# Three two-tile blocks and one single tile take their FFN input mixing on VectorE instead of in folded weights, with new step orders on five engines

## What was changed

`REST` loses the folded form of F1 for the first block of the first sequence, of F1 and F2 for the first block of the second sequence, and of F2 for the single tile behind that. Only the last tile keeps it. TensorE's list has 13 `fill` steps where it had 8: three early, two in the causal stage, and eight behind the last product of all, where one was; the three that stood between the first quads (`fill:3`, `fill:4`) and near quad 11 (`fill:5`) are gone from there. All lists but SyncE's are reordered. The `FILL` table, products that belong to named steps, is as before. These steps change engine: `xt:F1.0`, `relu:F1.0`, `relu:F1.1`, `cq:0` and `pt:0.0` go from ScalarE to VectorE; `sq:F1.1`, `cv:0`, `relu:F2.1` and `sq:F2.2` go from VectorE to ScalarE; `add:F2.0` goes from VectorE to GpSimd. ScalarE's `c_score:0.0` (the exponentials of the first causal tile) moves behind the last quad.

```diff
-REST = [(0, 0, 2, ("F1",)), (0, 2, 2, ()), (1, 0, 2, ("F1", "F2")), (1, 2, 1, ("F2",)), (1, 3, 1, ("F1", "F2"))]
+REST = [(0, 0, 2, ()), (0, 2, 2, ()), (1, 0, 2, ()), (1, 2, 1, ()), (1, 3, 1, ("F1", "F2"))]
...
 TENSOR_ORDER = """
-pre_norm:0 pre_xn:0 pre_norm:1 pre_turn:0 pre_xn:1 pre_proj:0 pre_sel:0 pre_turn:1 fill:0 fill:1 fill:2 pre_proj:1
-pair:0.0 pair:0.1 pre_v:0 pre_sel:1 pre_n2:0 pre_sel:2 pre_sel:3 pre_long:0 pair:1.0 pair:1.1 c_form fill:3 pre_turn:2
-pair:2.0 pre_len:0 pair:2.1 fill:4 pre_proj:2 pair:3.0 pair:3.1 pre_v:1 pv:0.0 pair:4.0 pair:4.1 pv:0.1 pv:1.0 pv:1.1
-pv:2.0 pair:5.0 pair:5.1 pv:2.1 pv:3.0 pair:6.0 pv:3.1 pair:6.1 pv:4.0 store:0 pair:7.0 pv:4.1 evac:0 pv:5.0 pair:7.1
-pv:5.1 pv:6.0 pair:8.0 pair:8.1 pv:6.1 pv:7.0 pv:7.1 pair:9.0 evac:1 comb:0 pair:9.1 pre_n2:1 pair:10.0 pair:10.1
-pv:8.0 pv:8.1 pair:11.0 pv:9.0 pair:11.1 fill:5 pre_long:1 comb:1 pair:12.0 pv:9.1 pair:12.1 pv:10.0 pv:10.1 pair:13.0
-pair:13.1 pv:11.0 pv:11.1 pair:14.0 pv:12.0 evac:2 pair:14.1 comb:2 pair:15.0 pre_len:1 pv:12.1 pair:15.1 pv:13.0
-pv:13.1 pair:16.0 pair:16.1 pv:14.0 pv:14.1 f_turn:F1.0 pair:17.0 evac:3 pv:15.0 pv:15.1 pair:17.1 pair:18.0 f_k:F1.0
-pair:18.1 f_r:F1.0 pair:19.0 pv:16.0 pv:16.1 pair:19.1 pair:20.0 evac:4 pv:17.0 pv:17.1 pv:18.0 pv:18.1 pair:20.1
-pair:21.0 comb:3 f_v:F1.0 pair:21.1 pv:19.0 pv:19.1 pv:20.0 store:1 pair:22.0 pair:22.1 store:2 pv:20.1 pv:21.0 pv:21.1
-pair:23.0 comb:4 c_turn:0 pair:23.1 pv:22.0 pv:22.1 pair:24.0 pair:24.1 pv:23.0 evac:5 pv:23.1 pair:25.0 c_q:0 c_v:0
-f_turn:F1.1 pair:25.1 pair:26.0 pv:24.0 pv:24.1 pair:26.1 pv:25.0 pair:27.0 comb:5 f_r:F1.1 f_k:F1.1 pair:27.1
-pair:28.0 pv:25.1 pv:26.0 pv:26.1 pv:27.0 store:3 pv:27.1 pair:28.1 pair:29.0 f_turn:F1.2 c_score:0.0 f_v:F1.1 f_k:F1.2
-pair:29.1 store:4 pair:30.0 f_r:F1.2 comb:6 f_v:F1.2 pair:30.1 pair:31.0 pv:28.0 pv:28.1 pair:31.1 pv:29.0 pv:29.1
-evac:6 pv:30.0 pv:30.1 pv:31.0 pv:31.1 c_turn:1 c_score:0.1 c_pturn:0.0 c_turn:2 comb:7 c_q:1 c_v:1 c_q:2 c_v:2
-c_score:1.2 c_pturn:0.1 c_score:1.3 fill:6 c_pv:0.0 evac:7 f_turn:F1.3 c_pv:0.1 c_pturn:1.2 c_score:2.0 f_turn:F1.4
-c_score:2.1 f_k:F1.3 f_r:F1.3 f_k:F1.4 c_pturn:1.3 f_v:F1.3 f_r:F1.4 f_v:F1.4 c_pv:1.2 c_pturn:2.0 c_pturn:2.1 c_pv:1.3
-c_pv:2.0 c_turn:3 c_pv:2.1 f_turn:F2.0 c_q:3 c_v:3 c_turn:4 c_score:3.2 c_q:4 c_v:4 f_k:F2.0 c_score:4.3 f_turn:F2.1
-c_pturn:3.2 f_r:F2.0 f_v:F2.0 c_pv:3.2 c_pturn:4.3 f_k:F2.1 f_r:F2.1 f_turn:F2.2 c_pv:4.3 f_k:F2.2 f_turn:F2.3 f_r:F2.2
-f_k:F2.3 f_turn:F2.4 f_v:F2.1 f_v:F2.2 f_k:F2.4 f_r:F2.3 f_v:F2.3 f_r:F2.4 f_v:F2.4 fill:7
+pre_norm:0 pre_xn:0 pre_norm:1 pre_turn:0 pre_xn:1 pre_proj:0 fill:0 pre_turn:1 pre_sel:0 fill:1 fill:2 pre_proj:1
+pair:0.0 pair:0.1 pre_v:0 pre_sel:1 pre_sel:2 pre_n2:0 pair:1.0 pair:1.1 pre_turn:2 pre_long:0 c_form pair:2.0
+pre_len:0 pair:2.1 pre_sel:3 pre_proj:2 pair:3.0 pair:3.1 pre_v:1 pv:0.0 pair:4.0 pair:4.1 evac:0 pv:0.1 store:0 pv:1.0
+pv:1.1 pv:2.0 store:1 pair:5.0 pair:5.1 pv:2.1 pv:3.0 pv:3.1 pair:6.0 pv:4.0 pair:6.1 pv:4.1 pair:7.0 pv:5.0 pv:5.1
+pv:6.0 pair:7.1 pair:8.0 pre_n2:1 comb:0 pair:8.1 pv:6.1 pair:9.0 pv:7.0 pair:9.1 pv:7.1 pair:10.0 pv:8.0 pair:10.1
+pv:8.1 pair:11.0 pre_long:1 evac:1 comb:1 pair:11.1 pv:9.0 pair:12.0 pv:9.1 pair:12.1 pv:10.0 pv:10.1 pre_len:1
+pair:13.0 pair:13.1 pv:11.0 pv:11.1 pair:14.0 pv:12.0 pv:12.1 pair:14.1 pv:13.0 pv:13.1 pair:15.0 pair:15.1 pv:14.0
+evac:2 pv:14.1 pair:16.0 f_turn:F1.0 comb:2 pair:16.1 pv:15.0 pair:17.0 pv:15.1 pair:17.1 evac:3 pv:16.0 pv:16.1
+pair:18.0 pair:18.1 f_k:F1.0 comb:3 pair:19.0 pv:17.0 pair:19.1 pv:17.1 pair:20.0 pv:18.0 pair:20.1 pv:18.1 pair:21.0
+pv:19.0 pv:19.1 pair:21.1 store:2 pv:20.0 pv:20.1 evac:4 pair:22.0 pair:22.1 comb:4 f_v:F1.0 pair:23.0 f_r:F1.0
+f_turn:F1.1 pv:21.0 pair:23.1 pair:24.0 evac:5 pv:21.1 pv:22.0 pair:24.1 pv:22.1 pv:23.0 pv:23.1 pair:25.0 pair:25.1
+f_k:F1.1 comb:5 c_turn:0 f_r:F1.1 pair:26.0 pair:26.1 pv:24.0 pv:24.1 pv:25.0 pv:25.1 pair:27.0 pair:27.1 pv:26.0
+pv:26.1 f_v:F1.1 f_turn:F1.2 pair:28.0 pair:28.1 pv:27.0 pv:27.1 pair:29.0 evac:6 c_v:0 f_k:F1.2 c_q:0 pair:29.1
+pair:30.0 f_r:F1.2 comb:6 c_score:0.0 f_v:F1.2 pair:30.1 pair:31.0 pv:28.0 pv:28.1 pv:29.0 pair:31.1 pv:29.1 pv:30.0
+pv:30.1 pv:31.0 pv:31.1 c_pturn:0.0 c_turn:1 c_score:0.1 fill:3 comb:7 c_q:1 c_v:1 c_turn:2 c_pv:0.0 c_score:1.2 c_q:2
+c_pturn:0.1 c_score:1.3 c_v:2 fill:4 f_turn:F1.3 c_pv:0.1 c_pturn:1.2 c_score:2.0 f_turn:F1.4 c_score:2.1 f_k:F1.3
+f_r:F1.3 f_k:F1.4 c_pturn:1.3 evac:7 f_v:F1.3 f_r:F1.4 f_v:F1.4 c_pv:1.2 c_pturn:2.0 c_pturn:2.1 f_turn:F2.0 store:3
+c_pv:1.3 c_turn:3 c_pv:2.0 c_pv:2.1 c_q:3 c_v:3 c_turn:4 c_score:3.2 c_q:4 c_v:4 f_r:F2.0 c_score:4.3 c_pturn:3.2
+f_k:F2.0 f_turn:F2.1 c_pv:3.2 f_turn:F2.2 c_pturn:4.3 f_v:F2.0 f_k:F2.1 c_pv:4.3 f_k:F2.2 f_r:F2.1 f_turn:F2.3 f_r:F2.2
+f_v:F2.1 f_v:F2.2 f_turn:F2.4 f_k:F2.3 f_r:F2.3 f_k:F2.4 f_v:F2.3 f_r:F2.4 f_v:F2.4 store:4 fill:5 fill:6 fill:7 fill:8
+fill:9 fill:10 fill:11 fill:12
...
 VECTOR_ORDER = """
...
-comb_add:0 comb:1 comb_total:1 comb_rec:1 comb_ctx:1 pre_dot:1 comb_add:1 evac:2 f_norm:F1.0 comb:2 f_aggr:F1.0
-comb_total:2 pre_len:1 f_xn:F1.0 pre_bits:1 comb_rec:2 comb_ctx:2 evac:3 sq:F1.0 comb_add:2 comb:3 f_v:F1.0
-comb_total:3 add:F1.0 evac:4 c_norm:0 comb_rec:3 c_aggr:0 c_xn:0 comb_ctx:3 comb_add:3 f_norm:F1.1 cx:0 comb:4
-f_aggr:F1.1 comb_total:4 comb_rec:4 f_xn:F1.1 evac:5 cv:0 xt:F1.1 comb_ctx:4 c_bias:0 f_step:F1.1 comb_add:4 f_mix:F1.1
-comb:5 comb_total:5 comb_rec:5 comb_ctx:5 comb_add:5 f_norm:F1.2 f_aggr:F1.2 sq:F1.1 f_xn:F1.2 xt:F1.2 c_score:0.0
-evac:6 f_v:F1.1 relu:F1.2 add:F1.1 sq:F1.2 c_norm:1 f_v:F1.2 comb:6 c_rec:0.0 c_aggr:1 comb_total:6 add:F1.2 c_norm:2
-comb_rec:6 c_aggr:2 comb_ctx:6 c_xn:1 comb_add:6 c_xn:2 evac:7 c_score:0.1 comb:7 comb_total:7 comb_rec:7 comb_ctx:7
-c_bias:1 comb_add:7 c_rec:0.1 f_norm:F1.3 f_norm:F1.4 f_aggr:F1.3 c_score:1.2 f_aggr:F1.4 f_xn:F1.3 c_score:1.3
-f_xn:F1.4 f_step:F1.3 c_pv:0.0 f_mix:F1.3 c_bias:2 c_pv:0.1 c_rec:1.2 c_score:2.0 c_score:2.1 c_rec:1.3 f_norm:F2.0
-f_v:F1.3 f_aggr:F2.0 add:F1.3 c_rec:2.0 c_norm:3 f_v:F1.4 c_aggr:3 c_rec:2.1 c_pv:1.2 f_xn:F2.0 add:F1.4 c_xn:3
-c_norm:4 c_pv:1.3 c_aggr:4 c_pv:2.0 f_norm:F2.1 c_xn:4 c_pv:2.1 f_aggr:F2.1 f_step:F2.0 c_bias:3 f_mix:F2.0 c_score:3.2
-f_xn:F2.1 f_norm:F2.2 c_bias:4 c_score:4.3 c_rec:3.2 f_aggr:F2.2 f_step:F2.1 f_mix:F2.1 f_xn:F2.2 c_pv:3.2 f_norm:F2.3
-f_aggr:F2.3 c_rec:4.3 relu:F2.1 f_v:F2.0 f_xn:F2.3 c_pv:4.3 f_norm:F2.4 f_aggr:F2.4 f_xn:F2.4 add:F2.0 sq:F2.2 f_v:F2.1
-add:F2.1 f_v:F2.2 add:F2.2 f_v:F2.3 add:F2.3 f_v:F2.4 add:F2.4
...
+comb_add:0 comb:1 comb_total:1 pre_len:1 comb_rec:1 pre_bits:1 comb_ctx:1 comb_add:1 f_norm:F1.0 f_aggr:F1.0 evac:2
+f_xn:F1.0 xt:F1.0 f_step:F1.0 comb:2 comb_total:2 comb_rec:2 f_mix:F1.0 comb_ctx:2 comb_add:2 evac:3 comb:3
+comb_total:3 relu:F1.0 comb_rec:3 sq:F1.0 comb_ctx:3 comb_add:3 evac:4 f_norm:F1.1 f_aggr:F1.1 f_xn:F1.1 comb:4 xt:F1.1
+f_step:F1.1 f_v:F1.0 add:F1.0 c_norm:0 comb_total:4 comb_rec:4 c_aggr:0 f_mix:F1.1 evac:5 c_xn:0 comb_ctx:4 relu:F1.1
+comb_add:4 comb:5 comb_total:5 comb_rec:5 comb_ctx:5 comb_add:5 f_norm:F1.2 f_aggr:F1.2 f_xn:F1.2 cx:0 f_v:F1.1 xt:F1.2
+add:F1.1 f_step:F1.2 f_mix:F1.2 c_norm:1 evac:6 relu:F1.2 sq:F1.2 cq:0 comb:6 comb_total:6 c_aggr:1 f_v:F1.2 c_bias:0
+add:F1.2 c_score:0.0 c_norm:2 comb_rec:6 comb_ctx:6 c_xn:1 c_aggr:2 comb_add:6 c_xn:2 c_rec:0.0 evac:7 pt:0.0
+c_score:0.1 comb:7 c_rec:0.1 comb_total:7 comb_rec:7 c_bias:1 comb_ctx:7 c_pv:0.0 comb_add:7 f_norm:F1.3 f_norm:F1.4
+f_aggr:F1.3 c_score:1.2 f_aggr:F1.4 f_xn:F1.3 c_score:1.3 f_xn:F1.4 f_step:F1.3 c_pv:0.1 f_mix:F1.3 c_bias:2
+f_norm:F2.0 c_score:2.0 f_aggr:F2.0 c_score:2.1 f_v:F1.3 c_rec:1.2 add:F1.3 f_xn:F2.0 c_norm:3 c_rec:1.3 c_aggr:3
+c_rec:2.0 f_v:F1.4 c_pv:1.2 c_rec:2.1 add:F1.4 c_xn:3 c_norm:4 f_step:F2.0 c_aggr:4 c_pv:1.3 c_pv:2.0 f_norm:F2.1
+c_xn:4 f_aggr:F2.1 f_mix:F2.0 c_bias:3 c_pv:2.1 c_score:3.2 f_norm:F2.2 f_xn:F2.1 c_bias:4 c_rec:3.2 f_aggr:F2.2
+c_score:4.3 f_xn:F2.2 f_step:F2.1 c_pv:3.2 f_mix:F2.1 f_norm:F2.3 f_step:F2.2 c_rec:4.3 f_aggr:F2.3 f_mix:F2.2 c_pv:4.3
+f_xn:F2.3 f_norm:F2.4 f_aggr:F2.4 f_v:F2.0 f_step:F2.3 f_xn:F2.4 f_mix:F2.3 f_v:F2.1 add:F2.1 f_v:F2.2 add:F2.2
+f_v:F2.3 add:F2.3 f_v:F2.4 add:F2.4
...
 SCALAR_ORDER = """
...
-pair:16.0 pair:16.1 pair:17.0 xt:F1.0 pair:17.1 pair:18.0 pair:18.1 pair:19.0 f_r:F1.0 pair:19.1 pair:20.0 relu:F1.0
-pair:20.1 pair:21.0 pair:21.1 pair:22.0 pair:22.1 pair:23.0 pair:23.1 pair:24.0 pair:24.1 pair:25.0 cq:0 pair:25.1
-pair:26.0 pair:26.1 pair:27.0 pair:27.1 relu:F1.1 f_r:F1.1 pair:28.0 pair:28.1 pair:29.0 pair:29.1 pair:30.0 f_r:F1.2
-c_score:0.0 pair:30.1 pair:31.0 pair:31.1 cx:1 cx:2 pt:0.0 cq:1 cv:1 c_score:0.1 pt:0.1 cq:2 cv:2 c_score:1.2 xt:F1.3
-c_score:1.3 xt:F1.4 pt:1.2 relu:F1.3 sq:F1.3 c_score:2.0 relu:F1.4 f_r:F1.3 sq:F1.4 pt:1.3 f_r:F1.4 c_score:2.1 pt:2.0
-pt:2.1 cx:3 xt:F2.0 cq:3 cv:3 cx:4 cq:4 cv:4 relu:F2.0 c_score:3.2 sq:F2.0 pt:3.2 xt:F2.1 c_score:4.3 f_r:F2.0 pt:4.3
```

(31 more changed lines are left out.)

## The computation

```python
def ffn(x, W_r, W_k, W_v, mu_r, mu_k):
    x_prev = jnp.concatenate([jnp.zeros((B, 1, C), x.dtype), x[:, :-1, :]], axis=1)
    xr = mu_r * x + (1.0 - mu_r) * x_prev
    xk = mu_k * x + (1.0 - mu_k) * x_prev
    r = jax.nn.sigmoid(jnp.einsum('btc,dc->btd', xr, W_r))
    k = jnp.einsum('btc,dc->btd', xk, W_k)
    k_act = jnp.square(jax.nn.relu(k))
    return r * jnp.einsum('btc,dc->btd', k_act, W_v)

x = x + hash_attention(layernorm(x), ...)   # 16 heads of 8, softmax over 512 keys
x = x + ffn(layernorm(x), ...)              # F1
x = x + causal_attention(layernorm(x), ...) # 1 head of 128
x = x + ffn(layernorm(x), ...)              # F2, the same weights as F1
```

## The kernel as it stood

| | before |
|---|---|
| median of 3 runs | 120.38 us (119.66 to 121.02) |
| profiled execution, its own time | 120.24 us |
| its span, slowest core (all cores 117.3 to 118.4) | 118.4 us |
| PE busy | 110.0 us (93%) |
| ACT busy | 89.0 us (75%) |
| DVE busy | 79.2 us (67%) |
| POOL busy | 24.9 us (21%) |

### Profiler output for the unedited kernel

One profiled execution on the slowest core, in us unless ns is written; L12 is line 12 of the kernel. 1 busy time (PEld: TensorE's weight loads), 2 busy tenths in 40 slices (PEclk: granted clock), 3 DMA queues, 4 the chain that ended last, 5 costly groups with the idle time before them and its releaser, 6 DMA issues.

```text
span 118.4 us, 3211 instructions; the slowest of 8 cores (117.3 to 118.4 us)
## 1 busy us (share of the span) xinstructions
PE 110.0 (93%) x1128; PEld 64.5 (54%) x1133; DVE 79.2 (67%) x328; ACT 89.0 (75%) x153; POOL 24.9 (21%) x39
## 2 busy tenths in 40 slices
PE   5999999899999999999999989999999899999960
PEld 2325854443463434454554536475596798588950
DVE  2654899902009866950478895596889999989670
ACT  4224999799999999899989888969567784664630
POOL 4263300900000002320001800200504343241100
PEclk9999999999999999999999999999999999999999
DMA  2672622055810000000000000000000000000131
GB/s 71 165 163 97 218 51 50 22 200 124 179 57 3 6 0 6 0 0 0 6 0 8 0 0 0 6 0 0 6 0 0 3 0 8 0 0 0 47 117 30
DMA packets 4851, 4.85 MB, mean 41 GB/s; under 512 B 480, under 2 KB 4576, under 8 KB 4832
## 3 DMA queue, kind: packets, MB, share of 16 engines
q1 hardware_dynamic: 4832, 4.62, 14.1%
HBM read 2.78 MB, written 1.84 MB: 39 GB/s over the span
## 4 chain that ended last, share of the span: by engine, by line
PE 59%; DVE 9%; issue 6%; ACT 6%; POOL 2%; DVEq 0%; POOLq 0%
PE banks L785 17%; PE banks L766 10%; ACT e_buf L1029 5%; PE banks L889 4%; PE banks L874 4%; PE banks L678 3%; PE banks L837 3%; PE banks L798 3%; PE banks L811 2%; PE banks L881 2%; POOL rstd L599 2%; DVE xn L606 2%; PE banks L812 2%; PE banks L827 1%; PE banks L828 1%
## 5 line engine op out<-in xcount | busy, mean ns | idle before, releaser
L1029 ACT ACTIVATE e_buf<-banks 128x1024 f32<-128x1024 f32 x64 | 61.4, 1033 | 5.5 <-PE banks L766 5.1
L785 PE MATMUL banks<-e_buf,v_aug 128*32 128x256 f32 x512 | 33.6, 384 | 0.3 <-ACT e_buf L1029 0.3
L599 POOL TENSOR_TENSOR rstd<-mean_var,minus_half 128x2 f32<-128x2 f32 (+2 forms) x18 | 12.5, 694 | 75.2 <-DVE mean_var L1061 75.1
L766 PE MATMUL banks<-q,k 32*128 32x256 f16 x256 | 20.8, 273 | 0.8 <-ACT e_buf L1029 0.3
L785 PEld LDWEIGHTS banks<-e_buf,v_aug 128*32 128x32 f32 x512 | 13.7, 109 | 12.5 <-issue 5.3
L766 PEld LDWEIGHTS banks<-q,k 32*128 32x128 f16 x256 | 6.6, 92 | 18.0 <-ACT e_buf L1029 10.8
L606 DVE TENSOR_SCALAR xn<-x_all,mean_var,rstd 128x128 f32<-128x128 f32 x32 | 11.5, 397 | 3.9 <-POOL rstd L599 3.8
L1212 DVE COPY u_sb<-banks 128x512 f32<-128x512 f32 x8 | 5.5, 686 | 5.9 <-PE banks L785 5.9
L1054 DVE BATCH_NORM_STATS2 stats<-x_all 128x6 f32<-128x128 f32 x32 | 7.8, 284 | 1.2 <-DMA x_all<-x 1.0
L678 PE MATMUL banks<-ident,xn 128*128 128x128 f32 x32 | 7.3, 303 | 1.3 <-DVE xn L606 1.1
L678 PEld LDWEIGHTS banks<-ident,xn 128*128 128x128 f32 x32 | 4.0, 149 | 4.6 <-issue 3.4
(11 more groups left out here) (149 smaller groups left out, 185.0 us busy)
## 6 DMA issues: line engine op xcount, KB each, us to landing
k<-halves_dram SPq DMA_DIRECT2D x5, 128.0 KB, 3.2
q<-halves_dram SPq DMA_DIRECT2D x5, 128.0 KB, 3.9
halves_dram<-hi SPq DMA_DIRECT2D x2, 256.0 KB, 2.4
halves_dram<-lo SPq DMA_DIRECT2D x2, 256.0 KB, 2.6
rest_in<-w_rest SPq DMA_DIRECT2D x1, 448.5 KB, 6.8
out<-x_all SPq DMA_DIRECT2D x3, 128.0 KB, 1.8
x_all<-x SPq DMA_DIRECT2D x2, 128.0 KB, 2.7
x_all<-x SPq DMA_DIRECT2D x1, 256.0 KB, 6.2
```

The source lines that it names most:

```text
L599: nc.gpsimd.tensor_tensor(rstd[:, N.i, b, tiles], mean_var[:, N.i, b, tiles, 1], minus_half[:, 0:len(ts)], ALU.pow).then_inc(N.pow_ready, 1)
L766: last = nc.tensor.matmul(s_buf[pair][:, h, r * u.width:(r + 1) * u.width], k16[own, u.b, q, (kt0 + r) * P:(kt0 + r + 1) * P], q16[own, u. ...
L785: last = nc.tensor.matmul(to[32 * h:32 * h + 32, at * u.width:(at + 1) * u.width], v_aug[:, u.b, kt, q * HQ + h, :], e_buf[:, n % E_BUFS, ...
L1029: nc.scalar.activation(e_buf[:, n % E_BUFS, 2 * pair:2 * pair + 2, :], s_buf[pair], ACT.Exp, scale=SCALE_A / SPLIT ** 2).then_inc(HA.exp_d ...
```

## Measured

Run time went down by 0.74%.

| | before | after |
|---|---|---|
| median of 20 runs each (lowest) | 120.51 us (119.66) | 119.69 us (119.04) |
| ratio to before | | 0.9926, 95% interval 0.9901 to 0.995 |
| profiled execution, its own time | 120.24 us | 120.23 us |
| its span, slowest core | 118.4 us | 118.3 us |
| median of its eight cores | 117.85 us | 117.05 us |

A forecast was written before the change was run, and what follows sets the result against it. TensorE was taken to bound the kernel where the change acts. Gains of 1.3 us inside the hash attention and 0.3 us behind it, with end products free, took 1.6 us off 120.38 us: 118.8 us, range 117.2 to 120.8 us.

The forecast's parts named there:

- TensorE's saving, 3.0 us: Unfolded products free TensorE: 1.7 us for two F1 blocks inside the hash attention, 1.3 us for F2's block and tile behind.
- Inside the hash attention, 1.3 of 1.7 us counted: F1 blocks: VectorE has room for the mixing and ScalarE loses small steps, so 1.3 of TensorE's 1.7 us is gained.
- Behind it, 0.3 of 1.3 us counted: Behind the hash attention: nearly full VectorE takes on 2.3 us, hands off about 1.2; only 0.3 of 1.3 us is gained.
- The way to the other side: Behind the hash attention VectorE becomes the limit: 1.1 us net plus a 1.3 us mixing chain, about 121.3 us; no own chance.
- The end products "cost nothing": At the kernel's end: the eight zero products run beside the last additions and stores and cost nothing.

## Looking back

### Why the range held and the gain was half of the forecast

- **The forecast:** 118.8 us, 1.6 us less, with 0.57 for a gain of over 1%. Measured were 0.9 us less (ratio 0.9926, 0.9901 to 0.995), at 119.69 us. The direction and the range (117.2 to 120.8 us) held; the gain was about half of what was said, and the outcome, within 1%, had been given a chance of 0.25.
- **Main cause.** Dropping the folded weights gives 1.8 us per core: with the folds put back under the new orders, the exponentials of the hash attention took 0.9 us longer and so did the stretch from them to the last addition. The new orders cost about 1 us by themselves: with the folds put back under them the kernel took 1.0063 of the time before (1.003 to 1.0096), which is 0.8 us, and the stretches of its profile are 1.1 us longer, 0.2 us in the exponentials, 0.4 us from them to the last addition, and 0.5 us behind that addition. The last part, about half, is the work of seven more zero products behind the last product. The prediction had no term for what the orders cost. What is left is the 0.9 us measured (0.6 to 1.2); the stretches of the two profiled executions give 0.5 us of it (the one behind the last addition is 0.2 us longer than with the folds put back), and the rest lies ahead of the first exponential, where single cores differ by over 1 us.
- **TensorE's saving, 3.0 us:** right as a sum over the list. A folded k product of a two-tile block was two products of 0.43 us on the chain of waits, and one of 0.43 us is left; the kernel has 1116 products where it has 1138 with the folds put back. TensorE's busy time fell by less, from 109.7 to 107.5 us on core 1.
- **Inside the hash attention, 1.3 of 1.7 us counted:** too much. With the folds put back the exponentials take 71.8 us from first to last, without them 70.9 us: 0.9 us. I took VectorE's room there (19.71 of 30 us busy before) as a sign that its mixing would hold up nothing. But TensorE's one longer wait for VectorE between 50 and 83 us grew from 0.2 to 0.6 us on every core, which is half of the 0.8 us missing; where the other half went is open.
- **Behind it, 0.3 of 1.3 us counted:** too little. The stretch from the last exponential to the last addition is 30.9 us with the folds and 30.0 us without, 0.9 us. I took VectorE's busy share (9.22 of 10 us) as a wall. It is 9.36 us after, and yet TensorE waits only 0.4 us for VectorE there. Here a full engine did not hold up another one, since its list had the results ready ahead of their use. By luck the two misses nearly cancel, 1.6 counted and 1.8 measured.
- **The way to the other side was real.** I named VectorE's mixing chains, waited out by TensorE, as what could turn the sign, at about 121.3 us (its own terms, 1.1 and 1.3 us added and 1.6 us taken off, give 121.2). With mixing on VectorE put into the old lists, TensorE waited 4.3 us for the mixed inputs, the granted clock fell behind those waits, and the kernel took 1.029 of the time before (1.0189 to 1.039), 3.5 us more. The new orders avoid it: under them nothing waited for the mixed inputs, as `f_step` and `f_mix` stand well ahead of `f_k`, with other work between them. They also move ten steps to other engines, and no run took the two apart.
- **The end products "cost nothing":** the term that was put at nothing, and wrongly. The time from the last addition to the end rose from 3.7 to 4.4 us (mean of eight cores). With one product instead of eight it was 3.5 us. With eight in the kernel before it rose to 4.2 us and the kernel took 1.010 of its time (1.0047 to 1.0153), all else being equal. Of the eight kernels profiled, the four with eight end products had 4.2 to 4.4 us there and the four with one had 3.5 to 3.8 us. The products do end beside the stores, 1.0 us behind the last addition and 3.4 us ahead of the end, as I had it; being idle otherwise did not make TensorE free.
- **How they cost it is only partly shown.** The last store lands later: 3.7 us from issue with eight products, 2.9 us with one (mean of eight cores). In the traces one 16 KB transfer of instructions starts 0.6 to 2.2 us behind the last addition with eight products, in the middle of the last store, and from 0.2 us ahead of it to 0.4 us behind it with one. The Trainium skill, "DMA: Bandwidth & Descriptors", section "Queues, rings and completion order", says that each of the 16 engines goes round its queues packet by packet; the later landings agree with such sharing, but no run here moved that transfer alone, so the mechanism is argued. With one end product and the two early ones back, the transfer started as early, and the last store still took 3.3 us, so its place is at most part of the cause. The landing itself is 0.7 us ahead of the end with eight products and 0.5 us with one; that 0.2 us adds to it.
- **The clock.** The prediction had no term for it. With two zero products less between the first quads, TensorE has only products of 1 to 256 columns from 14 to 17.4 us, and on some cores the granted clock fell from 1.00 to 0.50 for 3.4 us at about 17 us (16 of 144 cores, and 16 of 80 with the folds put back; 0 of 40 with the two products back). In the profiled execution the exponentials of such a core took 71.4 us instead of 70.9, though ScalarE stood idle for 1.4 us between 19 and 21 us. The Trainium skill, "TensorE: Matmul & The Clock Gate", section "Terms", prices a throttled time at (1 - K/N) of it, where K/N is the granted share, here 0.50; for this stretch that would be an estimate of 1.7 us. The trace differs with 0.5 us. A core that kept its clock has 0.7 us of idle time on TensorE just behind that place (20 to 22 us), so part of the loss can be made up; that this is the whole reason is not shown. Even the 0.5 us is loose, as cores that kept their clock took up to 71.3 us in other executions. That the dips moved the slowest core is not shown (117.8 us on average with and without them).
- **With both mended,** two products early and one at the end, the kernel took 0.9844 of the time before (0.9809 to 0.9879), 1.9 us less. So the forecast 1.6 us was there to be had, and the choice of zero products hid about 1.0 us of it. The mean core gained 1.3 us of the 1.9; most of the rest is that the slowest of the eight lay nearer to it.

### What to carry to other kernels

Work moved off the engine that sets the pace pays only with an order in which the receiving engine starts it well ahead of its use: the same move gained 1.8 us with such an order and lost 3.5 us without. Before calling an engine's high busy share a wall, look at who waits for it. Work that follows the last result is not free because its engine is idle: measure the time from the last result to the end, on every core. The slowest core of one profiled execution can hide a gain; compare stretches of all cores.

### What the runs showed of the hardware

- Seven more products of a zero tile (1.9 us of TensorE for eight) that end 3.4 us before the kernel does cost 0.5 to 0.9 us, in two kernels with different orders.
- The granted clock fell on some cores and not on others of the same execution, with the same list. In the profiled execution of the kernel after, core 3 fell from 1.00 to 0.50 at 17 us, and core 4, which began its exponentials at 11.6 us as core 3 did, kept 1.00. With two more zero products there, no core of 40 fell.
- Issuing a store of 64 or 128 KB took SyncE 0.33 to 0.35 us as a rule, and up to 1.8 us on five of eight cores of the kernel before, which put the last store's issue 1.7 to 1.8 us late on four of them. It occurred in the three kernels with the old orders and on no core of the five with the new ones. The cause is open.
- An addition of 128x256 floats took 0.73 us on GpSimd and 0.43 us on VectorE. The store of that block was issued 3.6 us ahead of the end of the last addition and landed 1.8 us later, so the slower addition lay off the path to the end (core 6 of the kernel after; no run moved this step alone):

```profile
108.01 0.73 POOL L964 TENSOR_TENSOR x_all<-x_all,gated 128x256 f32<-128x256 f32 x1
...
108.76 3.98 SPq L1457 DMA_DIRECT2D out<-x_all  x5
...
109.70 0.43 DVE L964 TENSOR_TENSOR x_all<-x_all,gated 128x256 f32<-128x256 f32 x1
```
